# Attention loop of a two-layer kernel: from pairs of heads to single heads

## The chip, the cores and the metric

One Trainium2 chip, all 8 of its cores. Every core runs the same program on its own data. The metric is device time in microseconds of the slowest core, as a median of several runs. In the tables PE is TensorE (matrix products), DVE is VectorE, ACT is ScalarE, POOL is GpSimd and SP the engine whose queue issues the transfers.

## The reference, cut to what matters

The input is four batches of 1024 tokens of width 128. A first layer adds causal attention with 8 heads of width 64 and a gated feed-forward to the tokens, a second layer adds a delta-rule recurrence with 4 heads and a binarised feed-forward. The change touches the attention of the first layer, and some work that lies between its steps:

```
q, k, v = t @ wq[h], t @ wk[h], t @ wv[h]          # 8 heads, 64 wide, N = 1024
score = q @ k.T * scale, masked above the diagonal
attn  = softmax(score)
out   = (attn @ v) * gates
x     = x + sum over h of out[h] @ wo[h]
```

## The kernel before

Each core computes the first layer for one whole batch, and the second with it; two cores share a batch, and each one's output is cut from what it computed. All is in 32-bit floats except the causal mask. There are five programs, one per engine, written out by hand. Each instruction waits for counters that others raise, and each engine works strictly in the order in which its program lists the work. Nothing is planned at run time: the order of the calls is the schedule.

Queries are cut into 8 tiles of 128 rows. For tile 0 the keys are 128 wide, for tile 7 they are 1024 wide. A tile with its 8 heads is 4 pairs of heads, so the loop has 32 pairs (`NP`). Q and K of a pair lie together: head 0 on partitions 0 to 63, head 1 on 64 to 127. One pair p passes through these steps:

1. `scores(p)`, L1485: for every 512 columns of keys one product of head 0, then one of head 1. Each contracts over 64 partitions, so it uses one half of the array's rows: head 0 the upper half, head 1 the lower. Then L1488 adds the causal mask through a bf16 product, once per head.
2. `maxima(p)` on DVE, L2092: the row maximum of each head out of PSUM.
3. `exponentials(p, hh)` on ACT, L927: exp of score less maximum into `Pbuf`, with the row sums.
4. `turn_part(p, hh, part)` on PE, L1468: the exponentials are transposed, 128 columns at a time, into bank 4 or 7.
5. `copy_turned`: DVE (L1970) copies head 0's into `PT`, ACT (L918) head 1's. Both heads pass through the same banks, so head 1's transposes wait until head 0's are copied, and the other way round.
6. `weighted_values(p)`, L1501: for every 128 keys one product of head 0 and one of head 1. Each gives 64 output rows: head 0 the left half of the array's columns, head 1 the right.

A product of two 32-bit operands stands in the profile as two weight loads and two MATMUL records (a transpose as one of each); so L1485 x8 is four products, and L1501 x32 is sixteen.

PSUM has eight banks of 512 columns. In the first half of the loop (tiles 0 to 3, "narrow") a head's scores take one bank; pairs use banks 0 and 1 or 2 and 3 in turn, and PE makes the scores of pair p+1 in the slot of pair p. In the second half ("wide") a head's scores take two banks, so one pair takes banks 0 to 3, and `scores(p)` waits until both heads of pair p-1 are exponentiated. In a slot PE then does `turn_part(p-1, 1)`, the output product of a tile that has ended (`attention_out`, L1535), other work (`extras`), `weighted_values(p-1)` and `turn_part(p, 0)`.

When a tile ends, DVE makes the scales of its rows (`gate_scales`, gsb, L2075) at the start of the next slot, PE transposes them (`turn_scales`, L1519), ACT copies them, DVE multiplies them in (L2084), and L1535 projects.

`extras(k)` holds work of the rest of the kernel, at numbered places: the gated feed-forward (`QUAD`), the projection of the second half of the keys and queries (`PROJECT_AT`, L1059), the binarised weights, and the front of the second layer (`FRONT`: L1106, convolution taps L1772, decays, the rows of a triangular solve). Slot p of the loop runs extras 2p and 2p+1. Banks 6 and 7 serve most of it. After the loop comes the second layer (`after_attention` and the long lists at the end of each engine), which the change leaves alone.

Of the kernel before, what the change touches and what calls it, by code (L numbers as in the profile page):

```python
# [13 lines left out]
P = 128  # L14
# [8 lines left out]
def build(nc, A, out):  # L23
# [7 lines left out]
    ROW = H  # L31
    UNITS = NT * ROW
    NP = NT * PAIRS
    NARROW = NP // 2
# [16 lines left out]
    with ExitStack() as ctx:  # L51
# [240 lines left out]
        def narrow(p):  # L292
            return p < NARROW


        def heads_banks(p, hh):
            return bank(2 * (p % 2) + hh) if narrow(p) else bank(2 * hh, 2)


        def parts(p):  # L300
            return 1 if narrow(p) else 2


        def parts_before(p):
            return sum(parts(i) for i in range(p))


        def turned_before(p):
            return 2 * parts_before(p)


        def part_of(p, part):
            n = p // PAIRS + 1
            middle = n if narrow(p) else (n + 1) // 2
            return (middle, n) if part else (0, middle)
# [6 lines left out]
        def weights_of(p, hh):  # L322
            return Pbuf[:, 2 * (p % 2) + hh, :]


        def turned_weights(p, hh):
            return PT[:, 2 * (p % 2) + hh, :]


        def scores_in(p):  # L330
            return ([0] if p == 0 else []) + ([p] if not narrow(p) and p < NP else []) + ([p + 1] if narrow(p + 1) else [])

        SLOTS = NP + 2


        def last_of(p):
            return p // PAIRS - 1 if p and p % PAIRS == 0 else None


        def out_of(p):  # L340
            return p // PAIRS - 1 if p > PAIRS and p % PAIRS == 1 else None
# [39 lines left out]
        def out_bank(tile):  # L381
            return bank(7 if tile < 3 else 6)


        def kk_bank(s, h):
# [3 lines left out]
        QUAD = {"k0": 1, "relu0": 2, "er0": 3, "xn1": 4, "turn1": 5, "turned1": 6, "v2_0": 8, "fo0": 9, "eg1": 10, "values1": 12,  # L389
                "values1b": 14, "mixed1": 13, "sign": 14, "alpha": 14, "G1": 13, "ramp": 16, "k1": 19, "relu1": 20, "er1": 21,  # L390
                "v2_1": 22, "fo1": 23}

        PROJECT_AT = (25, 27, 29, 31)
# [228 lines left out]
        def _(act):  # L622
# [75 lines left out]
            def place_q(half, pair):  # L698
                nth = half * PAIRS + pair
                tiles = slice(half * 4, half * 4 + 4)  # L700
                at = (2 * (nth % 2) if half == 0 else 6)
                act.wait_ge(S("q_projected"), nth + 1)
                act.activation(Qp[:, tiles, pair, :], bank(at).rearrange("p (t n) -> p t n", t=4), ACT.Copy, scale=SCALE).then_inc(S("q_placed"), 1)
# [209 lines left out]
            def copy_turned(p, part):  # L913
                if p >= 2:
                    act.wait_ge(S("pv_done"), p - 1)
                act.wait_ge(S("PT_turned"), turned_before(p) + parts(p) + part + 1)
                first, last = part_of(p, part)
                act.activation(turned_weights(p, 1)[:, first * P:last * P], turn_bank(part)[:, 0:(last - first) * P],  # L918
# [3 lines left out]
            def exponentials(p, hh):  # L922
                W, u = (p // PAIRS + 1) * P, 2 * p + hh
                if p >= 2:
                    act.wait_ge(S("PT_turned"), turned_before(p - 2) + (hh + 1) * parts(p - 2))
                act.wait_ge(S("max_ready"), u + 1)
                act.activation(weights_of(p, hh)[:, 0:W], heads_banks(p, hh)[:, 0:W], ACT.Exp,  # L927
# [22 lines left out]
            extras(2 * SLOTS - 1)  # L950
# [4 lines left out]
        def _(pe):  # L955
# [8 lines left out]
            def turn(i):  # L964
# [9 lines left out]
                for t in range(4):  # L974
                    ins = pe.transpose(bank(7)[:, t * P:(t + 1) * P], tn[:, t, :], ident[:, :])
# [3 lines left out]
            def gates(i):  # L979
# [3 lines left out]
                for t in range(4):  # L983
                    ins = pe.matmul(bank(7 if i else 4)[:, t * H:(t + 1) * H], TT[:, (i * 4 + t) * P:(i * 4 + t + 1) * P],
# [4 lines left out]
            def hidden(i):  # L989
# [8 lines left out]
                for t in range(4):  # L998
                    ins = pe.matmul(bank(7)[:, t * P:(t + 1) * P], xr[:, t * P:(t + 1) * P], w3T[:, 0, :],
# [4 lines left out]
            def values(i, t):  # L1004
# [6 lines left out]
                pe.matmul(bank(6 + t % 2 if i else 4 + t), TT[:, (i * 4 + t) * P:(i * 4 + t + 1) * P],  # L1011
# [13 lines left out]
            def quad_slot(k):  # L1025
# [7 lines left out]
                if k == QUAD["v2_0"]:  # L1033
# [9 lines left out]
            def project(half, pair):  # L1043
# [14 lines left out]
                for c, (weights, done) in enumerate(((wq_sb, "q_projected"), (wk_sb, "k_projected"))):  # L1058
                    pe.matmul(bank(at + c), weights[:, 2 * pair:2 * pair + 2, :].rearrange("p h e -> p (h e)"),  # L1059
# [64 lines left out]
            def f_hidden(s, t):  # L1124
# [4 lines left out]
                elif t == 0:  # L1129
                    pe.wait_ge(S("PTa_copied"), parts_before(NP))  # L1130
                    pe.wait_ge(S("PTb_copied"), parts_before(NP))
# [326 lines left out]
            def turn_part(p, hh, part):  # L1458
                pe.wait_ge(S("exp_done"), 2 * p + hh + 1)
                if hh:  # L1460
                    pe.wait_ge(S("PTa_copied"), parts_before(p) + part + 1)
# [777 lines left out]
```

## Time and profile before

| | |
|---|---|
| median of 3 runs | 367.29 us (366.5 to 367.6) |
| the profiled execution, its own time | 367.54 us |
| its span on the slowest core (core 5) | 365.7 us |
| spans of the eight cores | 358.5 to 365.7 us |
| attention loop on that core | about 29.5 to 236.7 us |
| PE, DVE, ACT busy over the span | 283.5, 234.9, 148.8 us |
| scores L1485: MATMUL records, busy | 192, 41.6 us |
| transposes L1468: MATMUL records, busy | 288, 47.6 us |
| values L1501: MATMUL records, busy | 576, 43.8 us |

"Busy" is the time in which at least one instruction of the engine was under way. Where two products run side by side, or one enters the array while the last leaves it, that time counts once. For such products the distance from one group's start to the next group's start tells more than the length of one. PEclk is the share of full clock that was granted to TensorE: 1.00 is 2.4 GHz and 0.50 is 1.2 GHz, and a mean between them says how much of a stretch was at either level.

### The profile page before, as it was taken

What the parts mean: (1) busy time and instruction counts of PE and PEld (TensorE: products, weight loads), DVE (VectorE), ACT (ScalarE), POOL (GpSimd) and SP (SyncE); (2) the same over time, 40 slices, a digit from 0 to 9 for tenths busy, and PEclk for the clock granted to TensorE, in tenths of its full rate; (3) what the DMA queues carried; (4) which work ended last, traced back from release to release, by engine and by line L of the source; (5) the groups of instructions that cost most, each with busy time, mean ns of one, the idle gap of its engine ahead of it and who ended that gap; (6) DMA issues with size and microseconds to landing.
All of it is one profiled execution on the core that took longest, in us unless ns stands there. A gap on an engine that the chain in (4) does not pass through costs nothing.

```text
span 365.7 us, 6780 instructions; the slowest of 8 cores (358.5 to 365.7 us)
## 1 busy us (share of the span) xinstructions
PE 283.5 (78%) x2647; PEld 205.3 (56%) x2647; DVE 234.9 (64%) x502; ACT 148.8 (41%) x332; POOL 83.3 (23%) x81
## 2 busy tenths in 40 slices
PE   0598789796898989878699998528768718996963
PEld 0345465463555765656487776515767516895952
DVE  2435734756454566886866669585999798544563
ACT  1224433434343665467534455409372620702011
POOL 1200300008410001815604005010747940000000
PEclk9999758789699999989989999876969975998695
DMA  5860000000000000000000000000000000000011
GB/s 128 174 66 1 2 1 0 2 0 2 0 0 2 3 1 2 0 2 0 2 0 4 3 2 2 0 2 0 0 1 2 4 0 0 3 2 2 2 31 30
DMA packets 9792, 4.34 MB, mean 12 GB/s; under 512 B 5024, under 2 KB 9504, under 8 KB 9760
## 3 DMA queue, kind: packets, MB, share of 16 engines
q1 hardware_dynamic: 9760, 3.89, 5.4%
q8 instruction: 22, 0.36, 0.4%
q14 instruction: 10, 0.08, 0.1%
HBM read 3.37 MB, written 0.52 MB: 11 GB/s over the span
## 4 chain that ended last, share of the span: by engine, by line
PE 55%; DVE 31%; ACT 7%; issue 5%; DMA 1%; SPq 0%; DVEq 0%; ACTq 0%
PE ps_all L1501 8%; PE ps_all L1468 8%; PE ps_all L1485 7%; PE ps_all L1217 6%; PE ps_all L1059 5%; DVE terms L1988 3%; DVE nb L2092 3%; DVE cy L1772 3%; PE ps_all L1299 2%; PE ps_all L1535 2%; DVE Tt L1992 2%; DVE gsb L2075 2%; PE ps_all L1134 2%; PE ps_all L1519 2%; PE ps_all L1174 2%
## 5 line engine op out<-in xcount | busy, mean ns | idle before, releaser
L2092 DVE TENSOR_REDUCE nb<-ps_all 128x1 f32<-128x128 f32 (+7 forms) x64 | 45.3, 750 | 21.3 <-PE ps_all L1488 21.2
L1501 PE MATMUL ps_all<-PT,V 128*64 128x128 f32 x576 | 43.8, 302 | 8.9 <-ACT PT L918 8.7
L1970 DVE COPY PT<-ps_all 128x384 f32<-128x384 f32 (+3 forms) x48 | 25.2, 553 | 38.6 <-PE ps_all L1468 38.5
L927 ACT ACTIVATE Pbuf<-ps_all,nb 128x128 f32<-128x128 f32 (+7 forms) x64 | 47.0, 745 | 4.6 <-DVE nb L2092 4.6
L1468 PE MATMUL ps_all<-ident,Pbuf 128*128 128x128 f32 x288 | 47.6, 295 | 1.2 <-ACT Pbuf L927 1.2
L1501 PEld LDWEIGHTS ps_all<-PT,V 128*64 128x64 f32 x576 | 35.7, 151 | 16.7 <-issue 15.7
L918 ACT ACTIVATE PT<-ps_all 128x384 f32<-128x384 f32 (+3 forms) x48 | 22.1, 489 | 53.5 <-PE ps_all L1468 53.3
L1485 PE MATMUL ps_all<-K,Qp 64*128 64x512 f32 (+3 forms) x192 | 41.6, 539 | 0.1
L1468 PEld LDWEIGHTS ps_all<-ident,Pbuf 128*128 128x128 f32 x288 | 33.4, 149 | 8.3 <-issue 5.1
L1485 PEld LDWEIGHTS ps_all<-K,Qp 64*128 64x128 f32 x192 | 16.6, 195 | 16.8 <-issue 15.5
L1299 PE MATMUL ps_all<-St,Qp 128*128 128x32 f32 x64 | 14.1, 307 | 12.6 <-ACT Qp L817 10.0
L1299 PEld LDWEIGHTS ps_all<-St,Qp 128*128 128x128 f32 x64 | 12.3, 236 | 16.4 <-ACT Qp L817 10.3
L1907 DVE TENSOR_TENSOR St<-ps_all,Bc 128x32 f32<-128x32 f32 x32 | 6.1, 190 | 16.8 <-PE ps_all L1299 16.4
L1988 DVE TENSOR_TENSOR terms<-Tt,Lt 128x2 f32<-128x2 f32 (+14 forms) x30 | 15.9, 530 | 0.7
L1772 DVE SCALAR_TENSOR_TENSOR cy<-qkv_in,conv_w,cy 128x512 f32<-128x512 f32 x12 | 13.7, 1184 | 4.1 <-ACT qkv_in L739 4.1
L1519 PE MATMUL ps_all<-ident,gsb 128*128 128x128 f32 x32 | 6.4, 334 | 12.3 <-DVE gsb L2075 12.2
L935 ACT ACTIVATE Rn<-ps_all 128x512 f32<-128x512 f32 x8 | 4.8, 599 | 26.2 <-PE ps_all L1519 26.2
L479 POOL TENSOR_TENSOR ce<-cy 128x512 f32<-128x512 f32 x2 | 2.1, 1040 | 57.1 <-ACT cy L649 57.1
L1217 PE MATMUL ps_all<-Rv,Tx 128*128 128x128 f32 (+1 forms) x64 | 9.4, 311 | 5.8 <-DVE Tx L1863 5.8
L927 ACT ACTIVATION_READ_ACCUMULATOR Pbuf<-ps_all,nb 128x1 f32 x64 | 13.5, 212 | 0.0
L1535 PE MATMUL ps_all<-wo_sb,xT_OT 128*128 128x128 f32 x64 | 10.1, 308 | 4.3 <-ACT gam L714 2.8
L1962 DVE COPY K<-ps_all 128x512 f32<-128x512 f32 x8 | 5.5, 692 | 12.2 <-PE ps_all L1059 12.2
(252 smaller groups left out, 551.9 us busy)
## 6 DMA issues: line engine op xcount, KB each, us to landing
X<-in_L_attn_tokens_dram SPq DMA_DIRECT2D x2, 256.0 KB, 3.8
hT<-in_L_ffn_w_dram SPq DMA_DIRECT2D x2, 256.0 KB, 5.6
kqT<-in_L_attn_wv_dram SPq DMA_DIRECT2D x1, 256.0 KB, 4.5
wq_sb<-in_L_attn_wq_dram SPq DMA_DIRECT2D x1, 256.0 KB, 5.2
wk_sb<-in_L_attn_wk_dram SPq DMA_DIRECT2D x1, 256.0 KB, 6.4
wo_sb<-in_L_attn_wo_dram SPq DMA_DIRECT2D x1, 256.0 KB, 6.1
Tt<-unit_dram SPq DMA_DIRECT2D x1, 256.0 KB, 9.0
out_dram<-res SPq DMA_DIRECT2D x1, 256.0 KB, 4.2
```

Of the source, the lines that this page charges most:

```text
L918: act.activation(turned_weights(p, 1)[:, first * P:last * P], turn_bank(part)[:, 0:(last - first) * P], ACT.Copy).then_inc(S("PTb_copied"), 1)
L927: act.activation(weights_of(p, hh)[:, 0:W], heads_banks(p, hh)[:, 0:W], ACT.Exp, bias=nb[:, u:u + 1], accum_out=rs[:, u:u + 1]).then_inc(S ...
L1059: pe.matmul(bank(at + c), weights[:, 2 * pair:2 * pair + 2, :].rearrange("p h e -> p (h e)"), TT[:, half * HALF:(half + 1) * HALF], start= ...
L1217: return pe.matmul(bank(at)[:, c:c + m], lhs[:, i, :], flat[:, i * n:i * n + m], start=True, stop=True)
L1299: pe.matmul(state_bank(s), Ax[:, n % NB, n // NB, :], St[:, state_before(s, n), :], start=True, stop=True).then_inc(S(f"AS{n}_done"), 1)
L1468: ins = pe.transpose(turn_bank(part)[:, (j - first) * P:(j - first + 1) * P], weights_of(p, hh)[:, j * P:(j + 1) * P], ident[:, :])
L1485: pe.matmul(heads_banks(p, hh)[:, c * 512:c * 512 + w], Qp[r, tile, pair, :], K[r, pair, c * 512:c * 512 + w], start=True, stop=c < tile // 4)
L1501: ins = pe.matmul(bank(5)[64 * hh:64 * hh + 64, pair * P:(pair + 1) * P], V[:, j, (2 * pair + hh) * E:(2 * pair + hh + 1) * E], turned_wei ...
L1772: v.scalar_tensor_tensor(row, qkv_in[:, i, k:k + CH * P], conv_w[:, i, k:k + 1], row, ALU.mult, ALU.add).then_inc(S(f"conv{i}_{k}"), 1)
L1970: v.tensor_copy(turned_weights(p, 0)[:, first * P:last * P], turn_bank(part)[:, 0:(last - first) * P]).then_inc(S("PTa_copied"), 1)
L1988: v.tensor_tensor(part, Tt[:, 0:i, :, 0:i].rearrange("p c b j -> p b c j"), Lt[:, 0:i, :, i].rearrange("p j b -> p b j").unsqueeze(2).to_b ...
L2092: v.tensor_reduce(nb[:, u:u + 1], heads_banks(p, hh)[:, 0:W], AX.X, ALU.max, negate=True).then_inc(S("max_ready"), 1)
```

## The change

The unit of the loop becomes one head u of one tile (64 units, `UNITS`) in place of a pair.

- PE makes the scores of unit s+2 in slot s, then the transposes of unit s, then the scale transposes, the output product and the extras, then the values of unit s-1. The scores of one head are now followed by that head's mask and by transposes; the other head's scores come a slot later. The same holds for the values.
- Narrow units use banks 0, 1 and 2 in turn, wide units banks 0-1 and 2-3 in turn. The scores of unit u wait for the exponentials of unit u-3 (narrow) or u-2 (wide).
- Bank 4 is read by DVE only, bank 7 by ACT only. A narrow unit is transposed as one part, into bank 4 if u is even and bank 7 if it is odd; a wide unit as two parts, its first half into bank 4 and its second into bank 7. `Pbuf` and `PT` keep four buffers, now of four units.
- The scales of a tile are made one slot before the tile's end, transposed one slot later, and multiplied in one slot after that.
- Extras that used bank 7 in the narrow half (turned tokens, gates, receptance, odd values, output of tiles 0 to 2, K projection) move to bank 3, and some of them by one or two slots. Slot s runs extras s, so they keep their place against the heads.

The number of products, transposes, maxima, exponentials and copies, and their sizes, stay as they were. No transfer changes. The core of the diff:

```diff
+        def score_banks(u):
+            return bank(u % 3) if narrow(u) else bank(2 * (u % 2), 2)
...
+        def parts_of(u):
+            return (u % 2,) if narrow(u) else (0, 1)
+        def tiles_of(u, part):
+            n = u // ROW + 1
+            if narrow(u):
+                return 0, n
+            return ((n + 1) // 2, n) if part else (0, (n + 1) // 2)
...
-        PROJECT_AT = (25, 27, 29, 31)
+        PROJECT_AT = (25, 27, 28, 29)
...
-            for p in range(SLOTS):
-                if p:
-                    extras(2 * p - 1)
-                if last_of(p) is not None:
-                    copy_scales(last_of(p))
-                if 1 <= p <= NP:
-                    for part in range(parts(p - 1)):
-                        copy_turned(p - 1, part)
-                if p < NP:
-                    exponentials(p, 0)
-                    exponentials(p, 1)
-                extras(2 * p)
+            exponential(0)
+            for s in range(SLOTS):
+                if s + 1 < UNITS:
+                    exponential(s + 1)
+                if s < UNITS and 1 in parts_of(s):
+                    copy_second_part(s)
+                if turned_scales_at(s) is not None:
+                    copy_scales(turned_scales_at(s))
+                extras(s)
...
+            def turn_weights(u):
+                pe.wait_ge(S("exp_done"), u + 1)
+                for part in parts_of(u):
+                    if part:
+                        pe.wait_ge(S("PTb_copied"), second_parts(u))
+                    else:
+                        pe.wait_ge(S("PTa_copied"), first_parts(u))
...
+            def scores(u):
+                tile, pair, hh = u // ROW, u % ROW // 2, u % 2
+                if u == NARROW:
+                    pe.wait_ge(S("exp_done"), u)
+                elif u > NARROW:
+                    pe.wait_ge(S("exp_done"), u - 1)
+                elif u >= 3:
+                    pe.wait_ge(S("exp_done"), u - 2)
...
                 for c in range(tile // 4 + 1):
                     w = min(512, (tile + 1) * P - c * 512)
-                    for hh in range(2):
-                        r = slice(64 * hh, 64 * hh + 64)
-                        pe.matmul(heads_banks(p, hh)[:, c * 512:c * 512 + w], Qp[r, tile, pair, :],
-                                  K[r, pair, c * 512:c * 512 + w], start=True, stop=c < tile // 4)
-                for hh in range(2):
-                    pe.matmul(heads_banks(p, hh)[:, tile * P:(tile + 1) * P], identb[:, :], causal[:, :],
-                              start=False, stop=True).then_inc(S("scores_done"), 1)
+                    pe.matmul(score_banks(u)[:, c * 512:c * 512 + w], Qp[r, tile, pair, :],
+                              K[r, pair, c * 512:c * 512 + w], start=True, stop=c < tile // 4)
+                pe.matmul(score_banks(u)[:, tile * P:(tile + 1) * P], identb[:, :], causal[:, :],
+                          start=False, stop=True).then_inc(S("scores_done"), 1)
...
-                    for j in range(*part_of(p, part)):
-                        for hh in range(2):
-                            ins = pe.matmul(bank(5)[64 * hh:64 * hh + 64, pair * P:(pair + 1) * P],
-                                            V[:, j, (2 * pair + hh) * E:(2 * pair + hh + 1) * E],
-                                            turned_weights(p, hh)[:, j * P:(j + 1) * P], start=(j == 0), stop=(j == tile))
+                    for j in range(*tiles_of(u, part)):
+                        ins = pe.matmul(bank(5)[64 * hh:64 * hh + 64, pair * P:(pair + 1) * P],
+                                        V[:, j, (2 * pair + hh) * E:(2 * pair + hh + 1) * E],
+                                        turned_weights(u)[:, j * P:(j + 1) * P], start=(j == 0), stop=(j == tile))
...
+            scores(0)
+            scores(1)
+            for s in range(SLOTS):
+                if s + 2 < UNITS:
+                    scores(s + 2)
+                if s < UNITS:
+                    turn_weights(s)
+                if turned_scales_at(s) is not None:
+                    turn_scales(turned_scales_at(s))
+                if out_at(s) is not None:
+                    attention_out(out_at(s))
+                extras(s)
+                if 1 <= s <= UNITS:
+                    weighted_values(s - 1)
...
+            maximum(0)
+            maximum(1)
+            for s in range(SLOTS):
+                if s + 2 < UNITS:
+                    maximum(s + 2)
+                if scales_at(s) is not None:
+                    gate_scales(scales_at(s))
+                if s < UNITS and 0 in parts_of(s):
+                    copy_first_part(s)
+                if scaled_at(s) is not None:
+                    scaled_rows(scaled_at(s))
+                if out_at(s) is not None:
+                    add_attention(out_at(s))
+                extras(s)
```

## Rows read from the trace of the kernel before

**Rows 1.** which execution, and each engine's busy time (page, part 1)
```profile
span 365.7 us, 6780 instructions; the slowest of 8 cores (358.5 to 365.7 us)
...
PE 283.5 (78%) x2647; PEld 205.3 (56%) x2647; DVE 234.9 (64%) x502; ACT 148.8 (41%) x332; POOL 83.3 (23%) x81
```

**Rows 2.** shares by engine of the chain that ended last (page, part 4)
```profile
PE 55%; DVE 31%; ACT 7%; issue 5%; DMA 1%; SPq 0%; DVEq 0%; ACTq 0%
```

**Rows 3.** stretches, one per query tile: length, busy of PE, PEld, DVE, ACT, POOL, clock, DMA
```profile
29.50:40.10 10.60, 8.28 (x55) 5.47 (x55) 6.79 (x24) 5.57 (x21) 1.04 (x1) 0.90 0.01 2
40.10:62.00 21.90, 18.82 (x96) 12.28 (x95) 8.87 (x20) 6.80 (x27) 2.48 (x2) 0.66 0.00 0
62.00:82.90 20.90, 17.84 (x114) 10.91 (x113) 13.45 (x29) 8.59 (x26) 0.00 (x0) 0.84 0.00 1
82.90:116.70 33.80, 27.02 (x172) 16.18 (x171) 16.96 (x24) 14.10 (x34) 14.03 (x14) 0.90 0.00 1
116.70:138.50 21.80, 19.68 (x182) 14.27 (x181) 14.42 (x37) 11.97 (x30) 0.00 (x0) 1.00 0.01 2
138.50:166.90 28.40, 25.12 (x208) 17.66 (x207) 22.12 (x35) 17.26 (x37) 11.84 (x9) 0.94 0.00 1
166.90:200.00 33.10, 29.08 (x278) 21.61 (x277) 23.85 (x37) 17.19 (x36) 13.70 (x12) 0.95 0.01 1
200.00:236.70 36.70, 31.84 (x387) 23.83 (x379) 26.59 (x56) 17.61 (x32) 4.79 (x3) 0.95 0.01 2
```

**Rows 4.** who made TensorE wait in the loop: total us, times, longest
```profile
PE ps_all L1519 <- DVE gsb L2075: 12.2, 5, 4.4
PE ps_all L1501 <- ACT PT L918: 8.7, 14, 0.8
```

**Rows 5.** TensorE's timeline over one wide pair: start, length, operation, count
```profile
207.32 1.99 PE L1485 MATMUL ps_all<-K,Qp 64*128 64x512 f32 x8
209.24 0.29 PE L1488 MATMUL ps_all<-causal,identb 128*128 128x128 bf16 x2
209.37 1.04 PE L1468 MATMUL ps_all<-ident,Pbuf 128*128 128x128 f32 x8
...
211.23 1.97 PE L1501 MATMUL ps_all<-PT,V 128*64 128x128 f32 x32
213.13 1.09 PE L1468 MATMUL ps_all<-ident,Pbuf 128*128 128x128 f32 x8
...
214.73 0.70 PE L1485 MATMUL ps_all<-K,Qp 64*128 64x512 f32 x2
```

**Rows 6.** score groups of narrow and wide pairs in the chain in order of time
```profile
82.95 1.06 PE ps_all L1485 x4
...
200.10 1.92 PE ps_all L1485 x8
```

**Rows 7.** timeline: two whole-array projections of 512 columns in succession
```profile
104.22 1.02 PE L1059 MATMUL ps_all<-TT,wq_sb 128*128 128x512 f32 x2
...
105.08 1.02 PE L1059 MATMUL ps_all<-TT,wk_sb 128*128 128x512 f32 x2
```

**Rows 8.** chain in order of time: 128-column matmuls, half array and whole array
```profile
211.30 1.90 PE ps_all L1501 x32
...
233.38 3.21 PE ps_all L1501 x32
...
313.53 3.49 PE ps_all L1217 x32
```

**Rows 9.** groups of VectorE and ScalarE by shape that bear on the loop
```profile
L1772 DVE SCALAR_TENSOR_TENSOR cy<-qkv_in,conv_w,cy 128x512 f32<-128x512 f32 x12 | 13.7, 1184 | 4.1 <-ACT qkv_in L739 4.1
...
L2092 DVE TENSOR_REDUCE nb<-ps_all 128x1 f32<-128x1024 f32 x8 | 9.4, 1218 | 2.7 <-PE ps_all L1488 2.6
...
L927 ACT ACTIVATE Pbuf<-ps_all,nb 128x1024 f32<-128x1024 f32 x8 | 8.9, 1124 | 0.0
...
L2075 DVE TENSOR_TENSOR gsb<-rinv,G 128x512 f32<-128x512 f32 x8 | 8.3, 1042 | 0.3
```

More of the change, by code:

```diff
@@ L289, in build, with narrow @@
         res = sb("res", [P, CH, D])
[L292 to L315, printed above, removed]
+        def narrow(u):
+            return u < NARROW
@@ L318, in turn_bank @@
         def turn_bank(part):
             return bank(7 if part else 4)
[L322 to L337, printed above, removed]
@@ L340, in out_of, with weights_of, turned_weights, tile_before @@
-        def out_of(p):
-            return p // PAIRS - 1 if p > PAIRS and p % PAIRS == 1 else None
+        def weights_of(u):
+            return Pbuf[:, u % 4, :]
+        def turned_weights(u):
+            return PT[:, u % 4, :]
+        SLOTS = UNITS + 2
+        def tile_before(s, after):
+            t = (s - after) // ROW
+            return t if (s - after) % ROW == 0 and 0 <= t < TILES else None
+        def scales_at(s):
+            return tile_before(s, ROW - 1)
+        def turned_scales_at(s):
+            return tile_before(s, ROW)
@@ L1058, in project @@
                 for c, (weights, done) in enumerate(((wq_sb, "q_projected"), (wk_sb, "k_projected"))):
-                    pe.matmul(bank(at + c), weights[:, 2 * pair:2 * pair + 2, :].rearrange("p h e -> p (h e)"),
+                    pe.matmul(bank((6, 3)[c] if half else at + c), weights[:, 2 * pair:2 * pair + 2, :].rearrange("p h e -> p (h e)"),
                               TT[:, half * HALF:(half + 1) * HALF], start=True, stop=True).then_inc(S(done), 1)
@@ L1455, in _ @@
             pe.wait_ge(S("wo_loaded"), 16)
[L1458 to L1461, printed above, removed]
-                elif part and narrow(p - 1):
-                    pe.wait_ge(S("k_placed"), 2 * PAIRS)
-                elif p:
-                    pe.wait_ge(S("PTb_copied"), parts_before(p - 1) + part + 1)
-                first, last = part_of(p, part)
-                for j in range(first, last):
-                    ins = pe.transpose(turn_bank(part)[:, (j - first) * P:(j - first + 1) * P], weights_of(p, hh)[:, j * P:(j + 1) * P], ident[:, :])
-                ins.then_inc(S("PT_turned"), 1)
@@ L1472, in scores @@
-            def scores(p):
-                tile, pair = p // PAIRS, p % PAIRS
-                if not narrow(p):
-                    pe.wait_ge(S("exp_done"), 2 * p)
-                elif p >= 2:
-                    pe.wait_ge(S("exp_done"), 2 * (p - 1))
-                if tile == NARROW // PAIRS:
+            def turn_weights(u):
[5 more added lines that the diff above has]
+                        pe.wait_ge(S("PTa_copied"), first_parts(u))
+                    first, last = tiles_of(u, part)
+                    for j in range(first, last):
+                        ins = pe.transpose(turn_bank(part)[:, (j - first) * P:(j - first + 1) * P], weights_of(u)[:, j * P:(j + 1) * P], ident[:, :])
+                    ins.then_inc(S("PT_turned"), 1)
@@ L2099, in extras @@
                 front_slot(k)
[L2102 to L2115 removed]
+            maximum(0)
[12 more added lines that the diff above has]
+                extras(s)
+            extras(SLOTS)
+            extras(SLOTS + 1)
             row_moments(3, slice(CH, TILES))
```

149 lines of the change are left out of this document (66 added, 83 removed).

## Prediction

> **What bounds the kernel now.** I read the page's first part to see which execution it is and how full each engine is [rows 1], then the chain that ended last [rows 2], then busy time stretch by stretch [rows 3]. The profiled execution took 367.54 us, 1.84 us more than its span of 365.7 us, and 0.25 us more than the median of 367.29 us, so a difference worked out from its rows can be added to the median as it is. TensorE holds 55% of the chain and VectorE 31% [rows 2]. The change touches only the attention loop, 29.5 to 236.7 us. In its 207.2 us PE is busy 177.7 us (the sum of its eight entries), VectorE 133.1, ScalarE 99.1 [rows 3]. VectorE's and ScalarE's cost per head at the widest tile, 1.22 us for the maximum and 1.12 us for the exponential [rows 9], is far below what a head costs PE there (below). So the loop is bound by PE's program, and by waits put into that program. PE's idle time in the loop is the difference of lengths and busy times, 29.5 us: 2.3, 3.1, 3.1, 6.8, 2.1, 3.3, 4.0 and 4.9 by tile [rows 3]. Two groups of waits make up 20.9 of it: 12.2 us in five waits for the row scales, and 8.7 us in fourteen waits of the values for ScalarE's copies [rows 4].
>
> The second thing to see is how PE's busy time is made. One wide pair of tile 7 runs from 207.32 to 214.73 us, 7.41 us, with PE busy throughout [rows 5]. Its scores take 1.92 us from the start of L1485 to the start of the mask, its values 1.90 us from 211.23 to 213.13. These are the numbers on which everything hangs, since they are times for two heads.
>
> **What it costs to take the heads apart.** Scores first. In tile 7 two heads need 2 x 1024 columns. A 512-column product that uses the whole array costs 0.86 us, from one start to the next (104.22 to 105.08) [rows 7], so one after the other four such products are 3.44 us. The pair took 1.92 us [rows 6]. At 512 keys (tile 3) a pair took 1.06 us, where two in a row would be 1.72 us. So the products of the two heads run side by side, one on array rows 0 to 63 and the other on 64 to 127, and a pair costs what one head costs: from the two sizes, (1.92 - 1.06)/4 = 0.215 us per 128 keys, plus 1.06 - 4 x 0.215 = 0.20 us of start and end. After the change a head's scores are followed by its own mask and transposes; its partner comes a slot later. The pair is gone, and each head pays this in full. Extra per pair of heads: 0.20 + 0.215n us with n key tiles; over 32 pairs (four for each n from 1 to 8, sum of n = 144) 6.4 + 31.0 = 37.4 us.
>
> Values in the same way. A tile-7 pair is 32 MATMUL records of 128 columns in 1.90 us, 59 ns each. Whole-array products of the same length take 3.49 us for 32, 109 ns each [rows 8]. So here too two heads run side by side, on the left and right columns of the array. One head alone has 16 records: 16 x 109 = 1.74 us, and 0.16 us is left as start and end of a group. Extra per pair: 0.16 + 0.218n us; over 32 pairs 5.1 + 31.4 = 36.5 us. Sum of both: **+73.9 us** at full clock. From below this term is nothing, if neighbouring single-head work should overlap in another way (a rival, below); from above it is the busy time of both lines plus their half-clock part, not much more, as the pairs' own starts and ends are in it.
>
> For the pair at 207.32 us the sum is 7.41 + 1.92 + 1.90 = 11.2 us, or 5.6 us per head, and there is no idle time in it that a better order could give back. VectorE needs per head about 1.2 us of maximum and ScalarE 1.1 us of exponential in those 5.6 us, plus copies and extras, so neither takes over in this stretch.
>
> The Trainium skill (TensorE: Matmul & The Clock Gate, Part 3, Measured speedup vs the span model) lists 3.07x for four row tiles at once, less than the number of tiles; it speaks for a smaller loss. At that share, 0.77, a pair would be worth 1.54 heads and not two, and the term above would be about +40 us instead of +73.9. The trace disagrees: the pair's price per 128 keys, 0.215 us, is one quarter of 0.86 us [rows 6, 7], a full factor of two. I keep the row.
>
> **What the new order gives back.**
> - The row scales are made a slot before the tile ends and are asked for behind the transposes of the next slot. One slot is 1 to 5.6 us of PE work, gsb takes 1.04 us [rows 9]. Their waits go: -12.2 us [rows 4]. What is late next is the exponential of the same unit, already made a slot earlier. Bounds -8 to -12.2.
> - The values of unit s-1 come behind the scores of s+2 and the transposes of s, so the copies they need have a slot's time. -8.7 us [rows 4]; bounds 0 and -8.7.
> - Of the other 29.5 - 20.9 = 8.6 us of idle time, waits at extras for chains of VectorE, ScalarE and POOL, slots that are longer hide a part. I take -3; bounds 0 and -8.6.
> - Each time PE has waited, its last product drains while nothing enters; that counts as busy. With fewer waits it goes. Eight transposes last 1.04 us [rows 5], seven distances of 0.109 and a last record of 0.28 us, of which 0.17 us is drain; some 0.16 us a time, at 64 places at the most 10 us. I take -6.
> - Clock. The granted clock averaged 0.90, 0.66, 0.84, 0.90, 1.00, 0.94, 0.95, 0.95 over the eight stretches [rows 3]; one minus that, times length, is 20.4 us, and with PE busy 86% of the time 17.5 us of PE time was lost to the lower level. A values group at 1.2 GHz took 3.21 us where one at 2.4 GHz took 1.90 [rows 8]; that was the loop's last group, behind the last wait for scales. Without such waits part of the low stretches should go. Tile 1 with 0.66 holds 7.4 of the 20.4, and is full of small steps that stay. I take -11, 1.3 of it that last group; bounds 0 and -17.5.
> - New stalls. VectorE keeps its own strict order, and the first layer's extras meet the second layer's convolution in slots 42 to 44: six taps at 1.18 us [rows 9] are 7.1 us, most of them in one slot, beside PE slots of some 4 us. The maximum of the unit two ahead and the first copy stand behind them, and the scores two ahead cover about one slot. +3, bounds 0 and +7. The moves of extras from bank 7 to bank 3, from slot 31 to 29 and so on move no work between engines: 0, since they lie in slots with two projections of 0.86 us each of PE work; bounds -1 and +2. Issuing 64 instead of 32 groups adds waits to the programs, but no instruction count on DVE, ACT or PE proper: 0, bounds 0 and +3.
>
> The Trainium skill (TensorE: Matmul & The Clock Gate, Part 1) says that the clock's low level is the default and that activity lifts it. Taken at its word for a loop in which PE hardly rests, the whole 17.5 us would come back rather than 11, and the sum would be 6.5 us lower. The trace agrees only in part: tile 1 had PE busy 18.8 of 21.9 us, a share as high as tile 2's, and ran at 0.66 against 0.84 [rows 3].
>
> **Sum.** 73.9 - 12.2 - 8.7 - 3 - 6 - 11 + 3 = +36 us. The stage behind the loop stays as it is, about 129 us. 367.3 + 36 = **403 us**.
>
> A check from the other side: PE's own time at full clock. Of 177.7 us busy, 17.5 are clock and about 10 are drains; 150 + 73.9 = 224 us, with no idle at all, against 207.2 us now. So even a perfect pipeline ends 17 us later: 384 us.
>
> **The rivals.**
> 1. The order gives back everything: all idle time, all of the low clock, all drains. 73.9 - 29.5 - 17.5 - 10 = +17, 384 us. For it: the scores run two ahead, which is deep against 1.2 us of maximum. Against: the clock of tile 1, and the convolution's taps. 8%.
> 2. The other side, faster: single heads lose nothing in the array. The mechanism is that the values of unit s-1, which use half of the columns, and the scores of unit s+2, which use half of the rows, stand next to each other in PE's program and could share the array, as could a head's two halves of a wide score row. Then the term of +73.9 is near 0 and only the gains stand: -12.2 - 8.7 - 3 and part of the clock, some -27, 340 us. It turns at about half: once less than 37 of the 73.9 us are paid, the kernel is faster. For it: nothing in the rows. Against: left columns and upper rows cross in one quarter of the array, and a pair's second 512 columns do not overlap its first, else 1024 keys would not cost 1.92 us where 512 cost 1.06 [rows 6]. 3%. At a partial loss near 37 us it is no change: 2%.
> 3. Slower still: PE's waits move to places where VectorE is behind, and the low clock goes with them. If none of the clock comes back, the copies' waits only change place and the taps cost 7 us: 73.9 - 12.2 - 3 + 7 = +66 at the worst, +50 as the middle between that and the forecast, 417 us. For it: PE's lowest clock in the loop, 0.66, was where its busy share was 86%, no lower than elsewhere [rows 3]. 9%.
> 4. The deeper pipeline does not happen, because bank 3 is now shared by output, gates, values and K projection, and PE waits for its readers. Some 2 to 4 us on top in tiles 1 to 3, 406 us; inside the forecast's range.
>
> **Chances.** Forecast 78% (390 to 416 us), rival 1 8%, rival 2 3%, no change 2%, rival 3 9%. The range for 8 times in 10 takes in rival 1's end and part of rival 3: 385 to 418 us. A difference of 0.3% (1.1 us) is what a measurement of this kernel can tell from none. Faster 3%, within 0.3% 2%, slower 95%.
>
> **What would show each step right or wrong.** Busy time of L1485 and L1501, 41.6 and 43.8 us in the table of the profile before, should each rise by about 30 us or more; a head's scores in tile 7 should take 1.92 us to the start of its mask, its values 1.9 us, and 16 records of L1501 should stand 109 ns apart. If two heads' scores and values stay at 1.9 us, the forecast is wrong at its root. The waits of L1519 for gsb and of L1501 for PT should be near zero. The stretches of tiles 4 to 7, 120.0 us before, should take about 30 us more than now, and tiles 0 to 3, 87.2 us before, about 6 us more. Tile 1's clock tells about the -11. A long wait of L1468 or L1485 in slots 42 to 46 would be rival 3. The stage behind the loop should keep its 129 us.

## The result and the profile after

The changed kernel took 403.99 us (median of 4 runs, 401.9 to 405.1) against 367.0 us for the kernel before. The ratio is 1.0999, with a 95% interval of 1.0951 to 1.1047: **37.0 us slower**. Ratios here and below leave out executions in which the cores of one die ran longer at a lower clock. The forecast was 403, with a range of 385 to 418. The profiled execution took 401.94 us, with a span of 400.1 us on its slowest core; the other seven cores' spans are 396.3 to 397.4 us.

The page after: its span, each engine's busy time, the granted clock in 40 slices and the shares of the chain.

```profile
span 400.1 us, 6711 instructions; the slowest of 8 cores (396.3 to 400.1 us)
...
PE 337.8 (84%) x2647; PEld 237.4 (59%) x2647; DVE 230.9 (58%) x502; ACT 150.9 (38%) x332; POOL 80.5 (20%) x81
...
PEclk9996999999999999999999999998696995799595
...
PE 72%; DVE 19%; ACT 3%; issue 3%; DMA 1%; SPq 0%; DVEq 0%; ACTq 0%
```

Against [rows 1, 2] PE's busy time rose by 54.3 us while VectorE's and ScalarE's stayed, and PE's share of the chain rose from 55% to 72%. The two lines on which the forecast hung, and the mask, in the page's groups (operation, count | busy us, mean ns | idle before):

```profile
L1512 PE MATMUL ps_all<-PT,V 128*64 128x128 f32 x576 | 76.8, 279 | 4.4 <-DVE xT_OT L2094 4.4
L1496 PE MATMUL ps_all<-K,Qp 64*128 64x512 f32 (+3 forms) x192 | 79.4, 521 | 0.1
...
L1498 PE MATMUL ps_all<-causal,identb 128*128 128x128 bf16 x64 | 14.7, 230 | 0.0
```

Scores, L1485 before and L1496 now, went from 41.6 to 79.4 us; values, L1501 and L1512, from 43.8 to 76.8 us. Counts and shapes are the same. One head of tile 7 in PE's timeline (start, length, operation, count):

```profile
256.27 1.98 PE L1496 MATMUL ps_all<-K,Qp 64*128 64x512 f32 x4
258.18 0.23 PE L1498 MATMUL ps_all<-causal,identb 128*128 128x128 bf16 x1
258.25 1.04 PE L1478 MATMUL ps_all<-ident,Pbuf 128*128 128x128 f32 x8
259.22 1.96 PE L1512 MATMUL ps_all<-PT,V 128*64 128x128 f32 x16
261.11 1.09 PE L1478 MATMUL ps_all<-ident,Pbuf 128*128 128x128 f32 x8
```

Scores of one head take 1.91 us to the start of the mask, where two heads took 1.92 us [rows 5]. Values of one head take 1.89 us, where two took 1.90. So a slot of one head costs here what its pair cost, in both lines. The loop in eight stretches (length, then busy PE, PEld, DVE, ACT, POOL, then clock, DMA share, GB/s), which answer to [rows 3]:

```profile
29.50:43.60 14.10, 12.87 (x58) 8.06 (x57) 6.43 (x23) 6.91 (x28) 1.04 (x1) 0.76 0.01 2
43.60:60.30 16.70, 16.70 (x98) 10.50 (x96) 8.65 (x22) 6.30 (x23) 2.03 (x2) 1.00 0.01 1
60.30:82.40 22.10, 21.07 (x116) 12.48 (x114) 13.45 (x29) 10.04 (x30) 4.83 (x7) 1.00 0.00 1
82.40:112.10 29.70, 29.70 (x150) 16.66 (x148) 13.75 (x23) 12.95 (x30) 8.90 (x8) 1.00 0.00 0
112.10:140.70 28.60, 27.61 (x178) 20.04 (x176) 14.22 (x34) 11.75 (x29) 0.00 (x0) 1.00 0.01 2
140.70:176.40 35.70, 34.37 (x204) 23.20 (x202) 20.65 (x33) 15.33 (x34) 8.62 (x7) 1.00 0.00 1
176.40:217.00 40.60, 39.07 (x244) 27.36 (x242) 22.12 (x35) 19.53 (x41) 14.90 (x14) 1.00 0.01 1
217.00:269.70 52.70, 50.54 (x438) 36.30 (x436) 29.56 (x59) 17.38 (x33) 4.79 (x3) 1.00 0.00 1
```

PE is idle 8.3 us in them (29.5 before), and the clock is 1.00 in all but the first stretch. The narrow half shrank from 87.2 to 82.6 us, the wide half grew from 120.0 to 157.6. A few microseconds of that split are only the place where it is cut, since scores now run two heads ahead. Who made PE wait in the loop (total us, times, longest), the answer to [rows 4]:

```profile
PE ps_all L1512 <- DVE xT_OT L2094: 4.4, 5, 1.1
PE ps_all L1217 <- ACT Rn L948: 0.9, 1, 0.9
...
PE ps_all L1478 <- ACT Pbuf L940: 0.5, 1, 0.5
```

The waits for gsb and for ScalarE's copies are gone. In their place PE waits 4.4 us at the first values of five tiles, for VectorE to have read the last tile's sums out of bank 5.

### The profile page after: what moved, and what is told of

Same layout as the page of the kernel before. It is cut to its first block, busy times and chain, and to the rows that moved or that the text cites. A ratio compares the mean times of both kernels' runs of the same rounds, so it can differ in the third digit from the quotient of the medians.

```text
span 400.1 us, 6711 instructions; the slowest of 8 cores (396.3 to 400.1 us)
## 1 busy us (share of the span) xinstructions
PE 337.8 (84%) x2647; PEld 237.4 (59%) x2647; DVE 230.9 (58%) x502; ACT 150.9 (38%) x332; POOL 80.5 (20%) x81
## 4 chain that ended last, share of the span: by engine, by line
PE 72%; DVE 19%; ACT 3%; issue 3%; DMA 1%; SPq 0%; DVEq 0%; ACTq 0%
PE ps_all L1496 18%; PE ps_all L1512 18%; PE ps_all L1478 7%; PE ps_all L1228 5%; PE ps_all L1070 4%; DVE terms L1998 3%; PE ps_all L1498 2%; PE ps_all L1310 2%; PE ps_all L1546 2%; PE ps_all L1022 2%; PE ps_all L1145 2%; DVE cy L1783 1%; DVE Tt L2002 1%; PE ps_all L1185 1%; DMA X<-in_L_attn_tokens_dram 1%
## 5 line engine op out<-in xcount | busy, mean ns | idle before, releaser
L2100 DVE TENSOR_REDUCE nb<-ps_all 128x1 f32<-128x128 f32 (+7 forms) x64 | 48.3, 757 | 99.5 <-PE ps_all L1498 99.5
L1512 PE MATMUL ps_all<-PT,V 128*64 128x128 f32 x576 | 76.8, 279 | 4.4 <-DVE xT_OT L2094 4.4
L1496 PE MATMUL ps_all<-K,Qp 64*128 64x512 f32 (+3 forms) x192 | 79.4, 521 | 0.1
L1512 PEld LDWEIGHTS ps_all<-PT,V 128*64 128x64 f32 x576 | 61.2, 137 | 20.3 <-issue 10.2
L1496 PEld LDWEIGHTS ps_all<-K,Qp 64*128 64x128 f32 x192 | 31.2, 188 | 26.4 <-issue 25.4
L1478 PE MATMUL ps_all<-ident,Pbuf 128*128 128x128 f32 x288 | 42.7, 275 | 0.5 <-ACT Pbuf L940 0.5
L1478 PEld LDWEIGHTS ps_all<-ident,Pbuf 128*128 128x128 f32 x288 | 30.9, 141 | 1.0 <-ACT Pbuf L940 0.8
L1498 PEld LDWEIGHTS ps_all<-causal,identb 128*128 128x128 bf16 x64 | 6.1, 95 | 28.3 <-issue 26.6
L1310 PEld LDWEIGHTS ps_all<-St,Qp 128*128 128x128 f32 x64 | 12.3, 235 | 17.5 <-ACT Qp L830 10.2
L1918 DVE TENSOR_TENSOR St<-ps_all,Bc 128x32 f32<-128x32 f32 x32 | 6.1, 191 | 17.5 <-PE ps_all L1310 17.0
L1498 PE MATMUL ps_all<-causal,identb 128*128 128x128 bf16 x64 | 14.7, 230 | 0.0
L727 ACT ACTIVATE ce<-ce 128x512 f32<-128x512 f32 x18 | 10.4, 623 | 7.8 <-DVE ce L1789 7.7
L940 ACT ACTIVATION_READ_ACCUMULATOR Pbuf<-ps_all,nb 128x1 f32 x64 | 12.8, 200 | 0.0
L1228 PEld LDWEIGHTS ps_all<-Rv,Tx 128*128 128x128 f32 x64 | 9.1, 227 | 5.9 <-issue 5.9
```

The lines of the kernel that those rows point to most:

```text
L940: act.activation(weights_of(u)[:, 0:W], score_banks(u)[:, 0:W], ACT.Exp, bias=nb[:, u:u + 1], accum_out=rs[:, u:u + 1]).then_inc(S("exp_do ...
L1228: return pe.matmul(bank(at)[:, c:c + m], lhs[:, i, :], flat[:, i * n:i * n + m], start=True, stop=True)
L1310: pe.matmul(state_bank(s), Ax[:, n % NB, n // NB, :], St[:, state_before(s, n), :], start=True, stop=True).then_inc(S(f"AS{n}_done"), 1)
L1478: ins = pe.transpose(turn_bank(part)[:, (j - first) * P:(j - first + 1) * P], weights_of(u)[:, j * P:(j + 1) * P], ident[:, :])
L1496: pe.matmul(score_banks(u)[:, c * 512:c * 512 + w], Qp[r, tile, pair, :], K[r, pair, c * 512:c * 512 + w], start=True, stop=c < tile // 4)
L1498: pe.matmul(score_banks(u)[:, tile * P:(tile + 1) * P], identb[:, :], causal[:, :], start=False, stop=True).then_inc(S("scores_done"), 1)
```

## Experiments

There are two questions: is the price that of taking the heads apart, and is what came back due to the new order? Kernels named b_ start from the kernel before, those named a_ from the changed one. Each of three groups of experiments had its own runs of the kernel before, with medians of 367.7, 367.9 and 367.0 us. For a_values_paired the text takes the time from the ratio, 375.6 us.

| kernel | median us | ratio to before, 95% |
|---|---|---|
| b_scores_split | 393.8 | 1.073 (1.069 to 1.078) |
| b_values_split | 382.8 | 1.040 (1.036 to 1.044) |
| b_both_split | 407.5 | 1.108 (1.106 to 1.111) |
| a_values_paired | 378.6 | 1.021 (1.014 to 1.028) |
| a_values_grouped | 391.0 | 1.066 (1.060 to 1.073) |
| b_scales_late | 366.9 | 0.996 (0.993 to 0.999) |
| a_scales_old_place | 414.0 | 1.126 (1.122 to 1.130) |
| a_one_ahead | 416.8 | 1.137 (1.133 to 1.141) |
| a_values_narrow_scores_paired | 364.3 | 0.991 (0.989 to 0.993) |
| a_all_paired | 350.2 | 0.955 (0.950 to 0.960) |

**Splitting the pairs in the old order.** Scores alone:

```diff
-                for c in range(tile // 4 + 1):
-                    for hh in range(2):
-                        pe.matmul(heads_banks(p, hh)[:, c * 512:c * 512 + w], ...)
-                for hh in range(2):
-                    pe.matmul(heads_banks(p, hh)[:, tile * P:(tile + 1) * P], identb[:, :], causal[:, :], ...)
+                for hh in range(2):
+                    for c in range(tile // 4 + 1):
+                        pe.matmul(heads_banks(p, hh)[:, c * 512:c * 512 + w], ...)
+                    pe.matmul(heads_banks(p, hh)[:, tile * P:(tile + 1) * P], identb[:, :], causal[:, :], ...)
```

> The kernel before, with only the scores taken apart: head 0's products and its mask, then head 1's. Theory 1 (heads of a pair run side by side in the array, and taking them apart pays the second head in full): 37.4 us more TensorE work, of which the loop's waits hide a few; L1485 busy from 41.6 to about 79 us, time 392 to 404 us, best guess 397. Theory 2 (the changed kernel is slow because of its order and its banks, the products cost the same alone or in pairs): within 3 us of before.

Measured: +26.1 us. The scores line of its page:

```profile
L1485 PE MATMUL ps_all<-K,Qp 64*128 64x512 f32 (+3 forms) x192 | 83.0, 541 | 0.1
```

Busy time rose by 41.4 us, in the same order as before. So the products' price does not depend on the new schedule, and 15 us of it did not reach the time even without one. Values alone, the loops over `hh` and `j` exchanged in `weighted_values`:

> The kernel before, with only the values taken apart: all of head 0's products of a tile, then all of head 1's. Theory 1: 36.5 us more TensorE work, L1501 busy from 43.8 to about 77 us, 392 to 403 us, best guess 397. Here the two heads still follow one another directly, so one product may overlap where they meet. Theory 2: within 3 us of before.

Measured: +15.1 us, half of what I expected. One pair of tile 7 in PE's timeline:

```profile
220.29 3.33 PE L1501 MATMUL ps_all<-PT,V 128*64 128x128 f32 x32
223.55 1.09 PE L1468 MATMUL ps_all<-ident,Pbuf 128*128 128x128 f32 x8
```

From 220.29 to 223.55 us the pair takes 3.26 us, not 2 x 1.90 = 3.80. The single records show why: the second head's first record starts together with the first head's fourth from the end, so four of them run side by side where the heads meet. In the changed kernel there is always other work between the two heads, so it has none of this overlap. Both together:

> The kernel before, with scores and values both taken apart, in the old order. Theory 1: the sum of the two, 73.9 us less what idle time and clock give back on their own; 422 to 438 us, best guess 430. The changed kernel has the same products in the new order and took 404.0, so the difference to it is what the new order is worth, about 26 us here. Theory 2: within 5 us of before.

Measured: +39.8 us, not +62. Its two lines:

```profile
L1485 PE MATMUL ps_all<-K,Qp 64*128 64x512 f32 (+3 forms) x192 | 83.5, 543 | 0.1
...
L1500 PE MATMUL ps_all<-PT,V 128*64 128x128 f32 x576 | 61.3, 290 | 8.6 <-ACT PT L918 8.5
```

They are up by 41.9 and 17.5 us, 59.4 in all; 20 us of that did not reach the time. A part of the 20 is low clock in the lines themselves, for the profiled execution took 412.1 us, more than the median. The loop's rows (further down) show 12.8 us directly: PE's idle time went from 29.5 to 16.7 us. The changed kernel, at 404.0 us, is only 3.5 us faster than this one, although it was to be 26. Part of that difference is the overlap of the meeting heads (61.3 us busy here, 76.8 there), so the two don't yet have equal products. Theory 2 is refuted by all three.

**Putting the values together in the new order.** In a_values_paired the values of a pair come in every second slot:

```diff
-                if 1 <= s <= UNITS:
-                    weighted_values(s - 1)
+                if s % 2 == 0 and 2 <= s <= UNITS:
+                    weighted_values(s - 2)
```

> The changed kernel, with only the values put together again: in every second slot the values of the two heads of a pair, product by product in turn. Theory 1: 36.5 us less, and the five waits of the values for the row scales' product (4.4 us) mostly go too; 364 to 371 us, best guess 367, the same as before the change. Theory 2: the values now wait for two units' copies, no gain, 400 us or more.

Measured: 375.6 us by the ratio, 28 us less than the changed kernel, and 5 us above the range of theory 1. The missing 8 us show on its core 0: in the loop PE is idle 12.1 us there, against 8.1 on core 0 of the changed kernel, and the clock is 0.98 against 1.00, which is some 8 us at half speed and costs half of that. The values line of a_values_paired, and then the one of a_values_grouped, where the only difference is `for hh: for j`:

```profile
L1510 PE MATMUL ps_all<-PT,V 128*64 128x128 f32 x576 | 40.5, 287 | 0.0
```

> The changed kernel with the values of both heads in every second slot as in a_values_paired, but all of head 0's and then all of head 1's. If side-by-side products are what pairing gives, only the few that meet run together (61 to 63 us busy as in the old order with values split, against 76.8 and 40.5): 385 to 392 us. If the gain of a_values_paired came from doing values every second slot, with fewer changes of work, it stays near 375.

```profile
L1510 PE MATMUL ps_all<-PT,V 128*64 128x128 f32 x576 | 58.6, 280 | 0.3 <-ACT PT L931 0.3
```

The line fell by 36.3 us when the heads alternate and by 18.2 us when they follow one another; times fell by 28 and by 13 us. So it is the running side by side that counts, not the grouping by slots. And 391.0 against b_both_split's 407.5 us compares new and old order at nearly equal products: both have single scores and head-after-head values (58.6 and 61.3 us busy). **The new order is worth about 16 us** (15.5 by the ratios, whose intervals allow 2 to 3 us either way). One difference besides the order is left in this: a_values_grouped does the values only in every second slot.

**What in the order brings it.** The scales alone, moved in the old order by putting `turn_scales` behind `turn_part(p - 1, 1)`, and ScalarE's copies accordingly:

> The kernel before, with one wait of the order mended: TensorE transposes a tile's row scales behind the transposes of head 1, not ahead of them, and ScalarE copies them behind its copy of the turned weights. Theory A (the 12.2 us that TensorE waits for gsb are a loss by themselves, so the new order's earlier scales are worth about that): 355 to 360 us. Theory B (the wait only moves: what comes behind it was late anyway, for VectorE is the one behind in these slots): 364 to 368 us.

Measured: 366.9 us, ratio 0.996. PE's waits for gsb in it:

```profile
PE ps_all L1519 <- DVE gsb L2075: 8.0, 5, 4.0
```

Of 12.2 us 8.0 are still there; 4.2 us of waits went, and the time moved by 1 to 2 us. The time is in theory B's range. But VectorE still makes the scales as late as before here, so this does not test what it would bring to be rid of the whole wait in the old order. Put back in the new order:

> The changed kernel, with only the row scales put back: made at the start of the slot after the tile's last head, and transposed there ahead of the unit's weights. Theory A: 8 us or more are lost again, as five to eight waits of L1530 for gsb come back; 411 to 416 us. Theory B: a single-head loop hides them, 404 to 408 us. The old order with both splits showed 5.3 us of these waits, which lies between.

Measured: +10 us to 414.0. PE's waits for gsb in the loop of the slowest core are few:

```profile
PE ps_all L1530 <- DVE gsb L2085: 3.9, 3, 1.7
```

The next two fences show the longest of them on that core, and the stretches on either side of its end (60.0 to 69.2, and 69.2 to 82.9 us):

```profile
69.17 1.11 PE L1530 MATMUL ps_all<-ident,gsb 128*128 128x128 f32 x4 [1.72 <-DVE gsb L2085]
```

```profile
60.00:69.20 9.20, 7.48 (x34) 3.55 (x33) 6.68 (x16) 4.17 (x12) 0.00 (x0) 0.99 0.01 2
69.20:82.90 13.70, 13.09 (x45) 8.70 (x45) 4.88 (x10) 3.44 (x10) 0.00 (x0) 0.51 0.00 0
```

PE waited 1.72 us for gsb, and then the granted clock was 0.51 for 13.7 us (the 1.2 GHz level), while PE was busy 13.1 of them. In the changed kernel the stretch from 60.3 to 82.4 us ran at 1.00 (above). Half speed for 13.7 us is 6.8 us lost behind a wait of 1.7.

The wait alone does not bring this about. Core 0 of the same execution has the same 3.9 us of waits for gsb, the longest again 1.72 us. Its longest wait, and its loop in one row:

```profile
64.57 0.66 PE L1530 MATMUL ps_all<-ident,gsb 128*128 128x128 f32 x4 [1.72 <-DVE gsb L2085]
```

```profile
27.86:267.44 239.58, 229.93 (x1472) 153.37 (x1472) 130.00 (x257) 99.77 (x240) 45.55 (x41) 1.00 0.00 1
```

Core 4 is alike. Their loops take 239.6 us, 2.2 us more than the 237.4 us of six of the changed kernel's cores, all at a clock of 1.00. On the other six cores the loop's clock was 0.95 to 0.97, and it took 245.2 to 251.2 us. On core 3 the clock was 1.00 from 60 to 80 us, around the same wait, and lower before it (0.80 and 0.75 from 29.6 to 60 us). So the late scales cost 2 us as waits. The rest of the 10 us is low clock on six cores of eight, and the time is that of the slowest core; why the clock fell on these and not on cores 0 and 4 is not shown. The Trainium skill (TensorE: Matmul & The Clock Gate, HAM oscillation — how this bites in real kernels) describes idle gaps between dense stretches, longer than this one, after which the engine runs at half rate. The trace agrees on core 5 in the order of events; on cores 0 and 4 the same wait of 1.72 us was followed by full clock.

The depth of the scores:

```diff
-                if s + 2 < UNITS:
-                    scores(s + 2)
+                if s + 1 < UNITS:
+                    scores(s + 1)
```

> The changed kernel, with the scores made one head ahead of the transposes and not two. What the depth of two is worth by itself. Theory A (TensorE's own work sets the single-head loop, so depth is spare): in tile 7 the next scores, 1.9 us, the transposes, 1.0, and the values, 1.9, lie between a head's scores and its transposes, against 1.2 us of maximum and 1.1 us of exponential, so nothing is lost there; 1 to 4 us are lost in tiles 0 and 1, 404 to 408 us. Theory B (the depth is what keeps TensorE free of waits and at the high clock): waits of L1478 for Pbuf in many slots, and low-clock stretches with them, 415 us or more.

Measured: +12.8 us, to 416.8 us, which is theory B's range. But its waits of L1478 for Pbuf in many slots did not come: they are 1.4 us, in two places. What grew are waits at the extras, L1177 and L1217 for Rn, 4.5 us where the changed kernel has 1.7. The loops of four kernels in one row each, each on its slowest core, in this order: before, changed, a_one_ahead, b_both_split.

```profile
29.50:236.70 207.20, 177.67 (x1472) 122.20 (x1472) 133.07 (x258) 99.09 (x241) 47.88 (x41) 0.90 0.00 1
```

```profile
29.30:269.70 240.40, 232.13 (x1472) 154.80 (x1472) 129.03 (x258) 100.27 (x240) 45.11 (x41) 0.99 0.00 1
```

```profile
29.60:283.80 254.20, 240.00 (x1472) 158.34 (x1472) 132.02 (x256) 98.61 (x240) 45.52 (x41) 0.96 0.00 1
```

```profile
27.80:280.70 252.90, 236.20 (x1472) 156.42 (x1472) 134.23 (x258) 99.19 (x241) 46.35 (x41) 0.92 0.00 1
```

Length less PE's busy time is the idle time: 29.5, 8.3, 14.2 and 16.7 us. Twice one minus the clock, times the length, is the time at the low level: 41, 5, 20 and 40 us. One head less ahead adds 5.9 us of idle time and some 15 us at the low level, half of which is lost: 6 + 8 = 14 us for 12.8 measured. The cores differ here too: on cores 2 and 6 the loop's clock was 0.99, and their loops took 247.2 us, 9.8 us more than at full clock in the changed kernel. So the depth is worth about 10 us with hardly any low clock and 13 us on the slowest core; the scales' place is worth 2 us at full clock and 10 on the slowest core. These two parts overlap, since together they are more than the 16.

**The pairs in the new order.** In a_values_narrow_scores_paired the narrow scores come in pairs in even slots, in the same three banks. In a_all_paired the wide ones do too:

```diff
+                if s + 2 < NARROW:
+                    if s % 2 == 0:
+                        scores_of_pair(s + 2)
+                elif s % 2 and s + 2 < UNITS:
+                    scores_of_pair(s + 1)
                 if s < UNITS:
                     turn_weights(s)
+                if s % 2 and NARROW < s < UNITS:
+                    weighted_values(s - 3)
...
+                if s % 2 == 0 and (2 <= s < NARROW or s == UNITS):
+                    weighted_values(s - 2)
```

VectorE takes the maxima of such a wide pair on both sides of its copy, and ScalarE copies first and exponentiates then, in odd slots.

> a_values_paired with, in the narrow half, the scores of both heads made side by side in every second slot, in the same three banks; wide scores stay single. By the prices of the rows 16 pairs save 0.20 us each and 40 key tiles 0.215 us each, 11.8 us. If it all counts, 363 us, faster than the kernel before; if narrow slots are set by other engines' work or the clock falls, it is given back and the time stays within 4 us of a_values_paired, 371 to 376 us.

Measured: 364.3 us, 11 us under a_values_paired by the ratios, where the prices gave 11.8.

> a_values_narrow_scores_paired with the wide scores in pairs too: in every odd slot, into all four banks, once both earlier heads are exponentiated; the values of a pair come one pair later, so that 1.9 us of work lies over the maximum and the exponential. All products now run side by side as in the kernel before, with the new order's scales, banks and copies. By the rows 25.6 us of TensorE work go. A wide pair then has to wait for maximum and exponential by some 0.5 us each, 8 us in all, and the low clock may take a few more. Theory 1 (pairing is the price, and the order a gain of its own): 342 to 352 us. Rival (with the scores no longer ahead in the wide half the waits come back in full): 358 to 366 us.

Measured: **350.2 us, ratio 0.955**, 16.8 us faster than the kernel before and 53.8 us faster than the changed one. Its loop in one row, and a pair of tile 7:

```profile
29.40:218.90 189.50, 168.71 (x1472) 114.48 (x1472) 130.40 (x257) 99.25 (x240) 46.13 (x41) 0.95 0.01 1
```

```profile
199.43 1.99 PE L1516 MATMUL ps_all<-K,Qp 64*128 64x512 f32 x8
201.35 0.28 PE L1519 MATMUL ps_all<-causal,identb 128*128 128x128 bf16 x2
201.47 1.04 PE L1481 MATMUL ps_all<-ident,Pbuf 128*128 128x128 f32 x8
202.45 1.97 PE L1531 MATMUL ps_all<-PT,V 128*64 128x128 f32 x32
204.34 0.65 PE L1220 MATMUL ps_all<-kqT 32*32 32x64 f32 x32
204.93 1.09 PE L1481 MATMUL ps_all<-ident,Pbuf 128*128 128x128 f32 x8
205.95 0.70 PE L1516 MATMUL ps_all<-K,Qp 64*128 64x512 f32 x2
```

The loop is 189.5 us (207.2 before), with idle time 20.8 us and about 19 us at the low level. The pair's scores are back to 1.92 us from start to mask, its values to 1.89, and from one pair's scores to the next it takes 6.52 us, without a tile's output product, against 7.41 us with one [rows 5]. So with all products in pairs a gain of 16.8 us is left, as at single scores. The order is not quite the same one: in the wide half the scores no longer run two heads ahead, and a pair's values come one pair later.

## Why the prediction was right, and where it was not

- **Heads side by side, the price of taking them apart.** Right in both mechanism and size for scores: +37.4 forecast, +37.8 busy. Values came to +33.0 against 36.5. A part of the old line was at low clock, so the old 43.8 us was no pure full-clock figure; against the 40.5 us of a_values_paired the difference is 36.3. The three b_ kernels that split and the three a_ kernels that pair confirm the mechanism. The share of 0.77 worked out from the table of the Trainium skill (TensorE: Matmul & The Clock Gate, Part 3, Measured speedup vs the span model) was rightly set aside: two heads cost 1.92, one head 1.91 us.
- **Rival 2, that neighbours overlap anyway.** Wrong for the changed kernel. But a weak form exists that this rival did not name: heads whose values directly follow one another overlap for about 0.5 us at tile 7.
- **Waits for gsb and for the copies, -20.9.** They went, and PE's idle time fell by 21 us (29.5 to 8.3 in the stretches). The step that failed is the cause I gave. I booked all -36 as what the *new order* gives back. b_both_split shows that the old order covers 13 us of idle time by itself, and up to 20 of the 59 us by the medians, as longer products fill a part of its waits (those for gsb fell from 12.2 to 5.3 us there); at nearly equal products the new order is worth about 16 us. Nor is a wait a term of its own length: in the old order 4.2 us of waits for gsb went and 1 to 2 us of time with them, and in the new order 3.9 us of them came back for 2.2 us at full clock and 10 on the slowest core.
- **Clock, -11.** Undersized on this core. Low-level time in the loop fell from 41 to 5 us, some 15 to 18 us of PE time. I had taken tile 1 as unable to change; it ran at 0.66 before and at 1.00 after. Here the rule of the Trainium skill (TensorE: Matmul & The Clock Gate, Part 1) that activity lifts the clock, which I had discounted, was nearer. One reading was loose: the 3.21 us group stood in a stretch at 0.60, so it is not the price at 1.2 GHz. What went the other way: the mask's line, 5.3 us more busy (9.4 before, 14.7 now), was not in the sum. It belongs to the splitting, for it is 15.2 us in b_scores_split too.
- **New stalls, +3.** The convolution taps in slots 42 to 44 made no wait of PE worth naming. The stall that came was another: 4.4 us at L1512 for VectorE's read of bank 5, since the values of the next tile's first head now come in the same slot as that read. I had not listed it.
- **Tiles.** +37.6 for the wide half and -4.6 for the narrow, where I forecast about +30 and +6. The shares by half were off, by the clock of tiles 1 and 2 above all.
- **The stage behind the loop** went from 129.0 to 130.4 us, as expected.

The total came out within 1 us partly because errors cancel: the clock gave more than booked and the values line less, the mask was missing, and the drains' -6 can't be told apart in the rows. The slowest core of the profiled execution lay 3 us above the others: in the first stretch its clock was 0.76, where six of the other seven had 1.00. What rests on measured rows is the sign, the main term, and the worth of the order as a whole.

Not tried by itself: the rule that each bank of turned weights is read by one engine only. The waits for ScalarE's copies did vanish with it, but order and depth changed along with it. The move of the extras from bank 7 to bank 3 was not tried by itself either.

## To carry to other kernels

Products that use half of the array's rows or columns should be issued in turn with a partner on the other half: read the price of a pair from start to start, against a whole-array product of the same length, before reordering anything that separates them. A schedule change and its granularity are two changes; here the new order with pairs kept was 17 us faster than the kernel before, and the same change with single heads 37 us slower. Look at all cores before a wait is priced: the same waits of 3.9 us stood in a loop 2 us longer where the clock stayed at 1.00, and 14 us longer on the core where it fell.

## What was not expected of the hardware

- Two heads' values issued head after head on different column halves overlap by some four records where they meet: 3.26 us for a pair, against 3.80 for two apart and 1.90 for two in turn.
- In one execution of a_scales_old_place a wait of 1.72 us was followed by 13.7 us at a granted clock of 0.51 on core 5, and by full clock on cores 0 and 4. On core 5 the engine was busy 7.5 of the 9.2 us before and 13.1 of the 13.7 us behind. On their slowest cores, kernels with nearly the same idle time in the loop, 14.2 and 16.7 us, stood at 20 and 40 us at the low level, so idle time in sum does not tell the clock.
